# Expert tiles started behind the first shared down product, with the last group's norm and routing among them

**Profile.** One profiled execution on the slowest core, in us unless ns is written; L12 is line 12 of the kernel. 1 busy time (PEld: TensorE's weight loads), 2 busy tenths in 40 slices (PEclk: granted clock), 3 DMA queues, 4 the chain that ended last, 5 costly groups with the idle time before them and its releaser, 6 DMA issues.

```text
span 524.1 us, 11110 instructions
## 1 busy us (share of the span) xinstructions
PE 456.7 (87%) x3599; PEld 400.9 (76%) x3599; DVE 329.8 (63%) x1370; ACT 286.9 (55%) x900; POOL 167.6 (32%) x169
## 2 busy tenths in 40 slices
PE   6999999999999999999998998988686999999400
PEld 5887788898887877887986787877575989999400
DVE  4485485645975736884745788759573444444696
ACT  2686647755756645677564657625223635555332
POOL 2996570400001140002355241570043324434300
PEclk8999999999999999999999999899787999999855
DMA  7821121401000010100212211121024323335723
GB/s 233 281 73 40 54 85 63 137 1 38 4 2 1 15 69 1 41 1 1 62 62 82 80 42 42 42 82 40 21 81 132 112 83 120 114 113 176 256 73 120
DMA packets 26542, 40.33 MB, mean 77 GB/s; under 512 B 3199, under 2 KB 17555, under 8 KB 26483
## 3 DMA queue, kind: packets, MB, share of 16 engines
q1 hardware_dynamic: 21532, 27.88, 17.0%
q0 software_dynamic: 3408, 9.34, 4.7%
q10 hardware_dynamic: 1547, 2.40, 1.5%
HBM read 26.98 MB, written 12.63 MB: 76 GB/s over the span
## 4 chain that ended last, share of the span: by engine, by line
PE 67%; DVE 13%; ACT 11%; issue 3%; another core or an unknown queue 3%; DMA 1%; SPq 0%; ACTq 0%; DVEq 0%
PE bank L271 15%; PE bank L273 13%; PE bank L272 13%; PE bank L732 5%; PE bank L694 4%; ACT probs L1001 4%; PE bank L705 4%; DVE xacc L1622 3%; PE bank L754 2%; PE bank L868 2%; PE bank L858 2%; PE bank L882 2%; DVE ot_lo L1218 2%; DMA xacc<-in_x_t 1%
## 5 line engine op out<-in xcount | busy, mean ns | idle before, releaser
L1001 ACT ACTIVATE probs<-probs,negmax 128x128 f32<-128x128 f32 x256 | 99.6, 393 | 50.2 <-DVE negmax L1193 50.2
L271 PE MATMUL bank<-w_hi,ot_hi 128*128 (+1 forms) x284 | 84.5, 298 | 7.8 <-ACT qkv L972 5.4
L272 PE MATMUL bank<-w_lo,ot_hi 128*128 (+1 forms) x284 | 82.0, 289 | 0.0
L273 PE MATMUL bank<-w_hi,ot_lo 128*128 (+1 forms) x284 | 81.5, 287 | 0.2 <-issue 0.2
L1193 DVE CUSTOM_DVE_ANT_0 probs<-bank,mask 128x128 f32<-128x128 f32 x256 | 60.9, 284 | 19.5 <-PE bank L694 15.7
L271 PE MATMUL bank<-xt_hi,w_hi 128*128 128x512 f32 x144 | 62.0, 430 | 4.7 <-DVE xt_lo L1164 3.0
L271 PEld LDWEIGHTS bank<-w_hi,ot_hi 128*128 128x128 f32 x284 | 55.6, 196 | 12.8 <-ACT qkv L972 8.2
L964 ACT ACTIVATE qkv<-bank,cols 128x512 f32<-128x512 f32 x64 | 42.4, 680 | 30.4 <-PE bank L273 28.5
L273 PE MATMUL bank<-xt_hi,w_lo 128*128 128x512 f32 x144 | 57.4, 399 | 0.0
L272 PE MATMUL bank<-xt_lo,w_hi 128*128 128x512 f32 x144 | 57.3, 398 | 0.0
L546 POOL DMA_INDIRECT y_dram<-qkv,w_raw x39 | 38.0, 975 | 59.8 <-ACT qkv L1101 58.4
(11 more groups left out here) (195 smaller groups left out, 1059.2 us busy)
## 6 DMA issues: line engine op xcount, KB each, us to landing
qkv<-xg_dram SPq DMA_DIRECT2D x39, 129.0 KB
ex_raw<-in_w_experts SPq DMA_DIRECT2D x18, 256.0 KB
w_raw<-in_w_quads SPq DMA_DIRECT2D x10, 256.0 KB, 5.8
xacc<-in_x SPq DMA_DIRECT2D x4, 512.0 KB, 4.0
ex_raw<-in_w_cross SPq DMA_DIRECT2D x4, 512.0 KB, 3.3
w_raw<-in_ctx_t_in ACTq DMA_DIRECT2D x4, 512.0 KB, 3.7
w_raw<-in_w_quads SPq DMA_DIRECT2D x3, 512.0 KB, 6.3
xacc<-in_x_t SPq DMA_DIRECT2D x3, 512.0 KB, 7.0
```

Of the source, the lines that this page charges most:

```text
L271: pe.matmul(o, a_hi, b_hi, start=first, stop=False)
L272: pe.matmul(o, a_hi, b_lo, start=False, stop=False)
L273: return pe.matmul(o, a_lo, b_hi, start=False, stop=last)
L1001: nc.scalar.activation(tile, tile, ACT.Exp, scale=-1.0, bias=negmax[:, s.par, h, j:j + 1], accum_out=sums[:, s.par, h, j:j + 1]).then_inc( ...
```

**Starting point.**

- time, median of 3: 527.37 us
- profiled execution: 525.86 us, span 524.1 us
- mean granted clock of TensorE: 0.949
- TensorE busy: 456.7 us (87%)
- VectorE busy: 329.8 us (63%)
- ScalarE busy: 286.9 us (55%)
- GpSimd busy: 167.6 us (32%)

**Computes.**

```python
x = _layernorm(x + attn(x))        # reshaped to B=4, S=512; 16 heads of 64, causal
x = _layernorm(x + xattn(x, ctx))  # mask j % n_q == i: one key left, so out = (ctx @ Wv) @ Wout + bout
shared = silu(x @ sh_up_w + sh_up_b) @ sh_down_w + sh_down_b
scores = softmax(x @ gate_w.T);  topk_w, topk_i = top_k(scores, 2)   # weights renormalised
h  = silu(einsum('nd,edh->neh', x, up_w) + up_b)
ye = einsum('neh,ehd->ned', h, down_w) + down_b
x = _layernorm(x + sum_over_top2(topk_w * ye) + shared)
```

**Modification.** After the three shared up products, only the shared down product of group 0 is done ahead of the tiles. The last group's second norm, transposes, routing and ranks, the other shared down products and the last shared up product stand behind tiles 5, 7, 9, 11, 13, 15 and 18 in TensorE's order, and in matching places of the other engines' orders; GpSimd's order stays. The shared down products all use banks 6 and 7, so the tiles turn in banks 4 and 5 alone up to tile 23. Blank rows that pad the regions are written from tile 13 on, two per tile. The early list is made in two parts, the counts in slot 32 and the rest in slot 33. The first group's expert additions begin with the last tile. One transpose of group 2 moves to an earlier place in its slot. The diff, cut:

```diff
-ALONE = 14
+ALONE = 23
 MIDDLE = (((G - 1) * 2 * GROUP - EARLY * P) + NE * (P - 1)) // P
-PAD_AFTER = 7
+PAD_AFTER = 13
...
-        sdn_bank = [bank[6:8], bank[4:6], bank[2:4], bank[6:8]]
+        sdn_bank = [bank[6:8]] * G
...
-                if PAD_AFTER <= i < PAD_AFTER + NE:
-                    pad = sp.value_load(pad_row[0:1, i - PAD_AFTER:i - PAD_AFTER + 1], min_val=0,
-                                        max_val=NE * REGION - P)
-                    sp.dma_start(xg_dram[bass.ds(pad, P), :], blank[:, :]).then_inc(padded, 16)
...
+                if PAD_AFTER <= i < EARLY:
+                    for f in range(2 * (i - PAD_AFTER), 2 * (i - PAD_AFTER) + 2):
+                        pad = sp.value_load(pad_row[0:1, f:f + 1], min_val=0, max_val=NE * REGION - P)
+                        sp.dma_start(xg_dram[bass.ds(pad, P), :], blank[:, :]).then_inc(padded, 16)
...
-                    pe.wait_ge(logits_taken, G)
-                    pe.wait_ge(place_ready, G)
-                    pe.wait_ge(count_taken, 2)
+                    pe.wait_ge(shared_added, 6)
...
-                    pe.wait_ge(o_added, 2 * UNITS)
+                    pe.wait_ge(logits_taken, G)
+                    pe.wait_ge(place_ready, G)
+                    pe.wait_ge(count_taken, 2)
                 elif g == 2:
-                    pe.wait_ge(silu_done, 4)
+                    pe.wait_ge(shared_added, 4)
...
-                    pe.wait_ge(shared_added, 4)
+                    pe.wait_ge(o_added, 2 * UNITS)
...
-                    pe.wait_ge(shared_added, 6)
+                    pe.wait_ge(silu_done, 4)
...
             shared_up(0)
             shared_up(1)
             shared_up(2)
-            shared_down(0)
-            shared_down(1)
-            x2_turn(G - 1, 0)
-            x2_turn(G - 1, 1)
             pe.wait_ge(ex_split, len(STAGED))
             pe.wait_ge(lists_ready, 1)
-            filler = {0: lambda: rank(G - 1), 8: lambda: shared_up(G - 1), 11: lambda: shared_down(G - 1)}
+            shared_down(0)
+            filler = {5: lambda: (x2_turn(G - 1, 0), x2_turn(G - 1, 1)), 7: lambda: route(G - 1), 9: lambda: rank(G - 1),
+                      11: lambda: shared_down(1), 13: lambda: shared_down(2), 15: lambda: shared_up(G - 1),
+                      18: lambda: shared_down(G - 1)}
             experts = {}
             tile_turn_x(0)
             tile_turn_x(1)
-            shared_down(2)
-            route(G - 1)
             for i in range(TILES + 2):
...
-            take_x2(G - 1, 0)
-            take_x2(G - 1, 1)
...
-                if i == 8:
+                if i == 5:
+                    take_x2(G - 1, 0)
+                    take_x2(G - 1, 1)
+                if i == 15:
                     shared_hidden(G - 1)
...
-            def list_early():
+            def list_counts():
 
                 counts = fr_bank[:, GT * NE:GT * NE + NE]
-                f, a = need[:, :], whole[:, :]
+                f = need[:, :]
                 dve.wait_ge(rank_done, G - 1)
                 nc.vector.memset(start[:, 2 * NE:2 * NE + 1], 0.0)
                 yield from tiles_in(counts, -(P / 2 - 0.5), f)
                 yield from tiles_in(counts, P / 2 - 0.5, top[:, 0:NE])
                 nc.vector.tensor_scalar(count[:, 3, :], f, -1.0, None, ALU.mult).then_inc(count_taken, 1)
+
+            def list_early():
+
+                f, a = need[:, :], whole[:, :]
...
+            def add_experts(g):
+                for c in range(2):
+                    dve.wait_ge(in_y[g][c], 16)
+                    if c == 1:
+                        dve.wait_ge(dve_step, at)
...
-            small[SLOTS] = lambda: itertools.chain(places(G - 2), list_early(), shift_logits(most))
+            small[SLOTS] = lambda: itertools.chain(places(G - 2), list_counts())
+            small[SLOTS + 1] = lambda: itertools.chain(list_early(), shift_logits(most))
             all_slots(lambda s: slot(s, inside, small), behind)
             stats1(G - 1)
             flush(root(0))
             norm1(G - 1)
             add_cross(G - 1)
...
             hidden_lo(0)
-            stats2(G - 1)
-            hidden_lo(1)
-            flush(root(1))
-            norm2(G - 1)
-            hidden_lo(2)
-            add_shared(0)
-            add_shared(1)
-            x2_lo(G - 1)
             tile_x_lo(0)
             tile_x_lo(1)
-            add_shared(2)
-            flush(best_two(G - 1))
-            parts = iter(())
+            parts = itertools.chain(moments_by_tile(1, G - 1), root(1), apply_by_tile(G - 1, 1, x2_ready))
             for i in range(TILES + 1):
                 if i + 2 < TILES:
                     tile_x_lo(i + 2)
@@ -1600,35 +1633,46 @@
                     tile_h_lo(i - 1)
                     drip(parts, 3)
                 if i == 0:
-                    flush(places(G - 1))
-                    parts = list_later()
+                    add_shared(0)
+                if i == 4:
+                    flush(parts)
+                if i in (6, 7):
+                    hidden_lo(i - 5)
                 if i == 7:
+                    parts = best_two(G - 1)
+                if i == 8:
                     flush(parts)
+                    x2_lo(G - 1)
+                if i == 9:
+                    parts = itertools.chain(places(G - 1), list_later())
+                if i in (12, 14):
+                    flush(parts)
+                    add_shared(i // 2 - 5)
+                if i == 16:
+                    hidden_lo(G - 1)
+                if i == 19:
+                    add_shared(G - 1)
                     parts = itertools.chain(weigh(most), shift_logits(last_four))
-                if i == 9:
-                    hidden_lo(G - 1)
-                if i == 12:
+                if i == 25:
                     flush(parts)
-                    add_shared(G - 1)
-            parts = iter(())
+                    parts = iter(())
+                if i == TILES - 1:
+                    parts = add_experts(0)
+                    drip(parts, 4)
```

More of the change, by code:

```diff
@@ L713, in slot @@
                     turn(0)
+                for then in first.get(s.p, ()):
+                    then()
                 fill(0)
@@ L903, in _ @@
                 behind.setdefault(after(g, 0), []).append(lambda g=g: cross(g, 1))
-            mid = {}
+            first, mid = {}, {}
             for g in range(G - 1):
                 behind.setdefault(after(g, 4), []).append(lambda g=g: x2_turn(g, 0))
-                mid.setdefault(after(g, 5), []).append(lambda g=g: x2_turn(g, 1))
+                (mid if g < G - 2 else first).setdefault(after(g, 5), []).append(lambda g=g: x2_turn(g, 1))
                 behind.setdefault(after(g, 5), []).append(lambda g=g: route(g))
@@ L1121, in _ @@
                 behind.setdefault(after(g, 4), []).append(lambda g=g: take_x2(g, 0))
-                mid.setdefault(after(g, 5), []).append(lambda g=g: take_x2(g, 1))
+                (mid if g < G - 2 else first).setdefault(after(g, 5), []).append(lambda g=g: take_x2(g, 1))
             behind[SLOTS + 1] = [lambda: take_cross(G - 1, 0), lambda: weights_exp(slice(0, TOK // P - GT)),
@@ L1290, in apply, with moments_by_tile, apply_by_tile @@
                 return last
+            def moments_by_tile(which, g):
+                for j in range(GT):
+                    at = issue(nc.vector.bn_stats(stats[:, which, j, :], xacc[:, g * GT + j, 0:D]))
+                    yield
+                dve.wait_ge(dve_step, at)
+                for j in range(GT):
+                    last = nc.vector.bn_aggr(mv[:, which, j, :], stats[:, which, j, :])
+                at = issue(last)
+                yield
+                dve.wait_ge(dve_step, at)
+            def apply_by_tile(g, which, done):
+                for j in range(GT):
+                    tile = xacc[:, g * GT + j, 0:D]
+                    last = nc.vector.tensor_scalar(tile, tile, mv[:, which, j, 0:1], rstd[:, which, j:j + 1],
+                                                   ALU.subtract, ALU.mult)
+                    if j < GT - 1:
+                        yield
+                last.then_inc(done, 1)
+                yield
             def stats1(g):
@@ L1543, in weigh @@
                 dve.wait_ge(dve_step, at)
+            def add_experts(g):
+                for c in range(2):
+                    dve.wait_ge(in_y[g][c], 16)
+                    if c == 1:
+                        dve.wait_ge(dve_step, at)
+                    for j in range(GT):
+                        tile = xacc[:, g * GT + j, 0:D]
+                        at = issue(nc.vector.scalar_tensor_tensor(
+                            out=tile, in0=yg[g][c][:, j, :], scalar=wbest[:, g * GT + j, c:c + 1], in1=tile,
+                            op0=ALU.mult, op1=ALU.add))
+                        yield
+                dve.wait_ge(dve_step, at)
             def select_rows():
@@ L1602, in _ @@
                 if i == 0:
-                    flush(places(G - 1))
```

(27 more changed lines are left out.)

**Predicted.** TensorE was taken to bound the kernel from the last attention slots to the last tile, then a VectorE chain. 527.4 - 2.0 (list) - 1.7 (additions) - 2 (left of 21) gives about 522.0 us, range 514 to 530.

**Effect.** The edit cost 1.3% of the run time.

The changed kernel takes 534.02 us, median of 10 runs (532.56 to 535.9), against 527.5 us before: ratio 1.0131, 95% interval 1.0106 to 1.0157. It is 6.5 us slower. The profiled execution has a span of 535.6 us (524.1 us before) at a mean granted clock of 0.935 (0.949 before). Some 2.2 us of that wider gap stand in the traces before the change acts (the third group's ranks start at 339.83 us, before at 337.64), so moments of the two traces are compared by what stands around them.

The account below looks back on a forecast made before the run.

Parts of the forecast that it names:

- the term for the new wait: At tile 8's output: ScalarE held until some 16 us after tile 9's fillers; TensorE 8-9 us idle, 3 at low clock.
- What there was to win: From the first shared down product to 430 us: idle TensorE and low clock lose about 21 us; about 2 remain.
- The way in which it was to end slower: Sends and padding stores delay tile 13's load, lengthening the hold at low clock: another 10 us, 532 us; slower 0.20.
- The 2.0 us of the split list: Attention output: second list part moves behind the last subtraction, which ran late though its input was ready; about 2.0 us saved.
- The 1.7 us at the tiles' end: Four to seven of the first group's eight expert additions fall before the last tile's end; 1.7 us saved.
- the price of the early start: At the tiles' earlier start: filling the tile pipeline costs some 4.5 us, crowded fillers 3.

**Why the prediction was wrong.**

The forecast was 522 us, faster; the kernel became slower, 534.0 against 527.5 us (ratio 1.0131).

**The main cause.** GpSimd's order puts the last group's eight sends ahead of every tile's result. The change moved these sends from the first tile to behind tile 9, so eight results had piled up behind them and two more joined, and 18 scatters ran without a break for 22.9 us (403.67 to 426.57 us). Until 429 us ScalarE and TensorE stood, without a releaser that the profile knows: ScalarE 11.4 us in one wait, TensorE idle for 9.6 of 15 us and then at half the clock. With nothing altered but the results of tiles 0 to 7 sent ahead of these sends, the changed kernel took 522.8 us, 11.2 us less, and 1% less than the kernel before.

**The step that failed** is the term for the new wait. The prediction had ScalarE held at tile 8's output, for want of a free result buffer, until some 16 us after tile 9's fillers, and priced it at 8 to 9 us of idle TensorE and 3 us at the low clock. Moment and price of the hold were right: the fillers ended at 400.2 us, ScalarE was let go at 416.4 us, held 13.8 us, and where no late load came first (the padding stores put off) TensorE stood 8.4 us for it. But the end of the hold was taken for the end of the loss, and it isn't: ScalarE and TensorE then stood until the whole backlog of scatters was through. Idle TensorE from 405 to 430 us was 13.7 us, and the half clock cost about 2.5 us each in 410 to 415 and 430 to 435 us and about 0.8 in 425 to 430, some 19.5 us in place of 11 to 12. With twelve result buffers instead of eight the hold had no cause left, and the kernel still took 532.5 us, with ScalarE standing 16.8 us until 3.1 us after the last scatter. So freeing the held buffer alone does not mend the loss.

The sign was readable in the trace of before: there VectorE or ScalarE had stood until 1.4 to 1.7 us after the end of each of the first three groups' sends, released by "remote", for 3.6 to 5.6 us, and ScalarE twice around the last group's sends, which ended at 395.50 us:

```profile
191.80 0.29 DVE L1193 CUSTOM_DVE_ANT_0 probs<-bank,mask 128x128 f32<-128x128 f32 x1 [3.78 <-remote]
...
283.29 0.69 ACT L1013 ACTIVATE ot_hi<-bank,cols 128x512 fp32r<-128x512 f32 x1 [5.62 <-remote]
...
395.57 0.38 ACT L1101 ACTIVATE qkv<-bank 128x256 f32<-128x256 f32 x1 [5.88 <-remote]
398.55 0.38 ACT L1088 ACTIVATE qkv<-bank 128x256 f32<-128x256 f32 x1 [2.60 <-remote]
...
399.81 0.66 PE L858 MATMUL bank<-ident,qkv 128*128 128x128 f32 x2 [4.46 <-DVE ot_lo L1502]
```

**What there was to win** was mis-sized for the same reason. The last line is the idle stretch of 395 to 400 us that the prediction counted, with the 2.5 us of half clock behind it, among the 21 us that the change was to win back. It hangs on ScalarE's wait of 2.60 us, over VectorE's low part: some 7 of the 21 us belong to a stand at the last group's sends, and the change only moves these sends. This is read in the trace; no run separates it.

**The way in which it was to end slower** named the hold, the padding stores and tile 13's load. Tile 13's load did come 5.1 us late. But with the padding stores put off until tile 16 was loaded, that gap went and the kernel took 535.1 us: TensorE stood 8.4 us one tile later, until ScalarE was let go. In the changed kernel the late load is hidden behind ScalarE's hold. With the results sent first it is not: there tile 13's load still costs 4.8 us of idle TensorE and 2.4 us of low clock behind it (405 to 415 us). Results first and padding put off were not run together.

**The 2.0 us of the split list**, to be saved as the attention output's low part no longer waits behind the second half of the list, were seen at the right place and not kept. The split alone took 526.9 against 526.8 us (0.9956 to 1.0031). The low part came 2.2 us sooner after the third group's first send, and VectorE's next addition still waited for 1.6 us after the eighth send, 11.6 us after the first, where it had been 11.4. A gain ahead of a fixed end is waiting time.

**The 1.7 us at the tiles' end**, for additions of the experts' results begun before the last tile was through, were 0.85 us: from the second last low part to the third norm's statistics 3.95 us against 4.80. Only four additions came early, and the last low part, which came 1.05 us after the one before it, now came 1.92 us after it, behind them.

**What was right:** the price of the early start. From 365 to 400 us TensorE was idle for 4.3 us, and the clock, 0.66 to 0.92 from 365 to 385 us, cost another 3.6 us, against 7.5 us forecast for filling and crowding. Its gain was not: with GpSimd's order mended the rest of the change is worth 4 us (522.8 against 526.8 us, ratio 0.9897, interval 0.9822 to 0.9972), where the prediction's terms without the hold come to 21 - 7.5 + 2.0 + 1.7, some 17 us.

What the engines stand for is not shown. The Trainium skill, "Runtime: NRT & Kernel Launch", section "Instruction fetch mechanics", says that each engine refills its instructions in blocks of 16 KiB over a DMA queue of its own, and that this is mostly hidden. The row `q8 instruction: 31, 0.51` of the profile (packets, MB) agrees with the block's size, as 0.51 MB by 31 is 16.5 KB (the only other such row, `q14 instruction: 24, 0.20`, has packets of half that); that it is mostly hidden no run here shows. Late instruction blocks would be one explanation, but the trace speaks against it: it has no instruction packet from 418 to 432 us of the changed kernel, and ScalarE and TensorE go on at 429 us. From 418 to 430 us it has only GpSimd's packets (21.6% of the DMA engines) and the loads' and padding's (6.9%). Why scatters at so small a share should hold other engines so long stays open.

**What to carry to other kernels.**

When a producer is put later in a fixed order, list what its engine does next: everything behind it piles up, and comes as one unbroken run. Put ahead of it in that order what is ready sooner; here that alone was worth 11.2 us. To cut the late sends in two on top of that cost 4 us, and a load waited 10.7 us for the later half. Do not count time saved ahead of a run of GpSimd scatters until something later is shown to start sooner. An idle time released by "remote" is a row to explain before predicting, all the more where it ends with the same event each time.

**What the runs showed of the hardware.**

While GpSimd's indirect scatters follow each other about 1.27 us apart, other engines may stand until the run is over, even when these scatters take only 21.6% of the DMA engines' time (418 to 430 us of the changed kernel): stands of 3.8, 5.6, 3.6 and 5.9 us in the kernel before, each at eight sends, 11.4 us with 18 scatters in the change, 16.8 us with twelve buffers. All but one ended 1.4 to 3.1 us after the last scatter; the one of 5.9 us ended 0.1 us after the eighth send, and a second of 2.6 us followed. With a run of eight cut after the fifth, VectorE's stand ended 1.1 us after the fifth and ScalarE's was gone. During the two longest, TensorE was not stopped but issued one product every 1.7 to 2.8 us. Not every engine stands, and not in every run: VectorE worked for most of the run of 18 (up to 421.7 us), and in a run of ten (403.6 to 416.3 us, results first) TensorE worked from 409.8 us on without a stand.
